# GpSimd's indirect transfers in groups of four, with a wait for the landing between the groups

## What was changed

GpSimd waits, after the fourth of the eight scatters of a segment, for the landing of these four, and does the same after the fourth gather. In segments 2 and 3 it also waits, before the first scatter, until all gathers of the segment before have landed.

```diff
                     pool.wait_ge(s_pos, s + 1)
+                    if s >= 2:
+                        for t in range(TT):
+                            pool.wait_ge(s_gat[t], 2 * 16 * s)
                     for t in range(TT):
                         for j in range(2):
                             nc.gpsimd.indirect_dma_start(
                                 out=xg_dram[s % 2],
                                 out_offset=bass.IndirectOffsetOnAxis(ap=pos[:, s, j, t:t + 1], axis=0),
                                 in_=xn["P"][:, t, :], in_offset=None).then_inc(s_sc[s], 16)
+                        if t == TT // 2 - 1:
+                            pool.wait_ge(s_sc[s], N_SC // 2)
...
                                 out=gat[:, t, j, :], out_offset=None, in_=yg_dram[s % 2],
                                 in_offset=bass.IndirectOffsetOnAxis(ap=ypos[:, s, j, t:t + 1], axis=0)
                                 ).then_inc(s_gat[t], 16)
+                        if t == TT // 2 - 1:
+                            for u in range(TT // 2):
+                                pool.wait_ge(s_gat[u], 2 * 16 * (s + 1))
```

## The program it belongs to

```python
def ffn(x):                                   # 1024 tokens, 8 experts, 2 of them per token, I = 640
    scores = sigmoid(x @ w_router.T)
    w, i = top_k(scores, 2); w = w / w.sum(-1)
    out = sum_e comb[t, e] * ((silu(x @ wg[e].T) * (x @ wu[e].T)) @ wd[e].T)
    return out + sum_j (silu(x @ sg[j].T) * (x @ su[j].T)) @ sd[j].T     # 2 shared experts
def scan(x):                                  # 16 states per channel
    dt, B, C = softplus(xp[:256]), xp[256:272], xp[272:]                 # xp = x @ W_xproj.T
    h = exp(dt * A) * h + dt * B * x;  y = (h * C).sum() + D * x
x = x + 0.5 * ffn(layernorm(x)); x = x + scan(layernorm(x)); x = x + 0.5 * ffn(layernorm(x))
```

## The kernel as it stood

| | before |
|---|---|
| time, median of 3 runs | 579.17 us |
| the profiled execution: its time / its span | 579.79 / 577.8 us |
| PE busy / VectorE busy / GpSimd busy | 530.4 (92%) / 327.5 (57%) / 231.3 (40%) us |
| GpSimd's issues of scatters / of gathers | 32, 31.6 us / 32, 30.8 us |
| granted clock, mean; in slice 32 of 40 (447.8 to 462.3 us) | 0.972; 0.5 |
| SyncE's wait for the scatters of the first segment | 9.6 us |
| DMA share / GB/s, 36 to 42 us | 1.03 / 413 |
| DMA share / GB/s, 454 to 458 us; 458 to 464 us | 0.16 / 66; 0.00 / 1 |
| the last eight gathers: first issue, last issue's end | 553.33, 563.11 us |
| the combine that uses them | from 570.45 us |

### Profiler output for the unedited kernel

One profiled execution on the slowest core, in us unless ns is written; L12 is line 12 of the kernel. 1 busy time (PEld: TensorE's weight loads), 2 busy tenths in 40 slices (PEclk: granted clock), 3 DMA queues, 4 the chain that ended last, 5 costly groups with the idle time before them and its releaser, 6 DMA issues.

```text
span 577.8 us, 11032 instructions
## 1 busy us (share of the span) xinstructions
PE 530.4 (92%) x4356; PEld 426.9 (74%) x4357; DVE 327.5 (57%) x654; ACT 157.8 (27%) x336; POOL 231.3 (40%) x208
## 2 busy tenths in 40 slices
PE   2999999899868999999698899999999699999996
PEld 2999996358838999447695799874478499964695
DVE  3634528122447999985485699999544333222115
ACT  1101122121117444442101744444220011222200
POOL 1050100502216999991542499999106300000050
PEclk9999999999978999999989999999999599999999
DMA  7999794202105455521211544553103110110021
GB/s 231 399 408 363 283 352 156 101 21 63 58 6 149 120 121 148 149 65 57 83 65 37 129 121 122 135 147 83 30 14 90 64 56 21 45 37 19 20 74 45
DMA packets 41988, 67.70 MB, mean 117 GB/s; under 512 B 5040, under 2 KB 24752, under 8 KB 41936
## 3 DMA queue, kind: packets, MB, share of 16 engines
q1 hardware_dynamic: 31344, 44.69, 26.4%
q10 hardware_dynamic: 7024, 12.19, 5.7%
q0 software_dynamic: 3568, 10.10, 5.1%
HBM read 48.74 MB, written 18.22 MB: 116 GB/s over the span
## 4 chain that ended last, share of the span: by engine, by line
PE 60%; POOL 12%; DVE 11%; issue 9%; another core or an unknown queue 4%; ACT 3%; DMA 1%; POOLq 0%; ACTq 0%; DVEq 0%
PE ps L492 26%; PE ps L517 10%; PE ps L507 9%; POOL region L922 8%; PE ps L530 7%; DVE ps L1002 4%; POOL xnt L935 4%; DVE xres L1110 2%; PE ps L541 2%; PE ps L659 2%; PE ps L689 1%; PE ps L648 1%; PE ps L536 1%; PE ps L682 1%
## 5 line engine op out<-in xcount | busy, mean ns | idle before, releaser
L492 PE MATMUL ps<-xt,w_gu 128*128 128x128 f32 x1360 | 165.1, 282 | 8.4 <-ACT xt L746 7.9
L492 PEld LDWEIGHTS ps<-xt,w_gu 128*128 128x128 f32 x1360 | 161.1, 197 | 15.5 <-ACT xt L746 12.0
L957 DVE SCALAR_TENSOR_TENSOR hb<-hb,ps 128x640 f32<-128x640 f32 x68 | 55.5, 816 | 164.3 <-ACT hb L728 151.5
L517 PE MATMUL ps<-w_dn,hb 128*128 128x256 f32 x520 | 121.2, 380 | 0.0
L517 PEld LDWEIGHTS ps<-w_dn,hb 128*128 128x128 f32 x520 | 95.3, 191 | 10.9
L492 PE MATMUL ps<-xnt,w_gu 128*128 128x128 f32 x720 | 91.9, 286 | 7.1 <-issue 6.5
L492 PEld LDWEIGHTS ps<-xnt,w_gu 128*128 128x128 f32 x720 | 88.6, 200 | 11.0 <-issue 9.7
L728 ACT ACTIVATE hb<-ps 128x640 f32<-128x640 f32 x68 | 47.4, 697 | 174.8 <-PE ps L492 119.6
L906 POOL DMA_INDIRECT region<-yg_rows,ypos x32 | 30.8, 962 | 159.3 <-DMA yg_rows<-ob 150.7
L935 POOL TENSOR_TENSOR xnt<-xnt,hh 128x512 f32<-128x512 f32 x64 | 81.7, 1280 | 0.0
L1002 DVE TENSOR_TENSOR_SCAN ps<-ps,region 128x512 f32<-128x512 f32 x64 | 78.2, 1222 | 0.3 <-POOL region L922 0.2
(11 more groups left out here) (102 smaller groups left out, 329.7 us busy)
## 6 DMA issues: line engine op xcount, KB each, us to landing
bcb<-bc_rows SPq DMA_DIRECT2D x22, 512.0 KB, 5.0
region<-bc_rows SPq DMA_DIRECT2D x10, 512.0 KB, 4.8
xg<-xg_rows SPq DMA_DIRECT2D x34, 128.0 KB
w_gu<-in_wg SPq DMA_DIRECT2D x4, 640.0 KB, 13.4
w_gu<-in_wu SPq DMA_DIRECT2D x4, 640.0 KB, 14.4
w_dn<-in_wd SPq DMA_DIRECT2D x4, 640.0 KB, 16.5
w_gu<-in_wg ACTq DMA_DIRECT2D x4, 640.0 KB, 5.2
w_gu<-in_wu ACTq DMA_DIRECT2D x4, 640.0 KB, 6.2
```

Source lines behind the costliest of these rows:

```text
L492: last = nc.tensor.matmul(gup(p)[:, c * P:(c + 1) * P], w_gu4[:, e, k, c * P:(c + 1) * P], x, start=(k == 0), stop=(k == KC - 1))
L517: ins = nc.tensor.matmul(outp(p), hb[:, p, c * P:(c + 1) * P], w_dn4[:, e, c, :], start=(c == 0), stop=(c == IC - 1))
L957: nc.vector.scalar_tensor_tensor(out=h, in0=h, scalar=1.0, in1=gup(p)[:, 0:I], op0=ALU.add, op1=ALU.mult).then_inc(s_a, 1)
```

## On the chip

Run time went down by 3.3%.

| | before | after |
|---|---|---|
| time, median | 579.03 us (4 runs, 577.82 to 580.29) | 560.44 us (4 runs, 559.39 to 562.34) |
| ratio, 95% interval | | 0.9672 (0.9641 to 0.9703): 18.6 us less |
| span of the profiled execution | 577.8 us | 558.3 us |
| granted clock, mean | 0.972 | 0.984 |

The account below looks back on a forecast made before the run. The prediction took the limit to be what other engines do while indirect transfers are sent, not the transfers' data. It summed 579.2 - 7 - 2 - 2 + 3 = 571 us, between 562 and 579.

Parts of the forecast that it names:

- instruction loads that queue behind the indirect transfers: Gather and scatter bursts: the unexplained gaps were read as instruction loads waiting behind GpSimd's indirect transfers; no separate size.
- a pause for the landing lets what waits get through: After every fourth transfer: a landing of 2 to 3 us in which a waiting load gets through.
- Third segment, whose sixteen transfers cost 12.4 us: Third segment, eight gathers and eight scatters: the burst becomes four of about 5 us, 7 of 12.4 us back.
- TensorE would still starve in one of the later bursts: Third segment: PE may still starve in a later burst, so only 7 of 12.4 us were expected back.
- about 9 of the 12.4 us in gaps and the rest to the clock: Third segment, TensorE's gate and up products: about 9 us lost in gaps, the rest to the clock falling afterwards.
- Gathers of the first two segments: First two segments: the pause in the gathers frees ScalarE earlier, 2 us gained in each.
- the last gathers land later: First two segments: the combine needs the last gathers, which land 2 to 3 us later, against ScalarE's gain.
- The second segment's scatter: Scatter of the second segment: the forecast sum has no term for it.
- First scatter: First segment's scatter under full weight traffic: another 5 us of wait brings the first routed tile about 3 us late.
- The last gathers: End of the kernel: sent from 553.3 to 563.1, used from 570.45 on, so their delay is free.

## Looking back

### Why the prediction missed on size and on mechanism

Forecast was 571 us, between 562 and 579; measured 560.44. The direction was right, the gain over twice what was forecast (18.6 us, not 8).

- **The main cause.** While GpSimd sends indirect transfers without a break, TensorE's semaphore updates come late, and in long bursts TensorE itself comes nearly to a stop. Before the change such an update came up to 14.4 us after the products that it reports, in a burst of sixteen transfers; after it, with at most four in a row, 1.3 us at most. The largest part is that burst: the wait that parts it into eight and eight alone gave a ratio of 0.9797, 11.8 us of 579; the whole change gives 0.9672. Twelve extra transfers put where the kernel had none made TensorE's updates 7.4 us late.
- **The mechanism forecast, instruction loads that queue behind the indirect transfers: wrong.** The step took waits without a recorded releaser for loads. Leaving out the overflow code, over which all engines jump just there, changed nothing (ratio 1.0013, 0.9979 to 1.0047) and the updates stayed up to 13.8 us late. The trace before says the same: between 436.7 and 465.6 us it has no packet of an instruction queue at all, while TensorE came nearly to a stop from 446 to 457.6. By the Trainium skill ("Runtime: NRT & Kernel Launch", section "Instruction fetch mechanics") a taken branch out of the loaded window forces a load before execution can go on; no run here shows a cost of it.
- **That a pause for the landing lets what waits get through: right in effect, for another reason.** It need not be the landing. With two small GpSimd operations in place of the waits, 2.2 us long, the kernel took 562.16 us (ratio 0.9688), though at the first scatter the transfers were still in flight.
- **Third segment, whose sixteen transfers cost 12.4 us, forecast 7 back:** 10.5 came back. The step that failed is that TensorE would still starve in one of the later bursts: bursts of four, 4.8 us long, end before the hold does harm. Even eight and eight left TensorE only 0.43 us of gap. The forecast also put about 9 of the 12.4 us in gaps and the rest to the clock; the rows have 6.7 us of gaps. After them, twenty products at a clock of 0.50 took 4.6 us in place of 2.2; the other 3.3 us are in the single products between the gaps. Another 1.9 us was lost to a clock drop just ahead of the burst. It is not the pauses' doing: the same stretch took 21.6 us with such a drop in a kernel without pauses, 20.5 and 22.4 before and after the change.
- **Gathers of the first two segments, forecast 2 us each:** 3.5, and 5.8 together with the scatter that follows the second. That the last gathers land later, which was to eat a part, cost nothing that shows: the pause is 2.5 us, less than the 4.3 us by which the update that ScalarE waits for came late behind the first gathers.
- **The second segment's scatter, put at nothing:** 4.4 us. It lies beside tiles that mix experts, where the chain of waits before named TensorE and "issue" and no unknown queue; the update of the up products was 6.6 us late there, and TensorE's down products were done 7.6 us after the up products, in place of about 2.3. I looked for the burst's harm only where the chain had an unknown wait.
- **First scatter, forecast +3:** 2.0, as the tile waits 2.0 us for its rows; SyncE's wait for the scatters grew from 9.6 to 13.9 us.
- **The last gathers, forecast free:** they are. From the first of them to the end of the span it is 24.5 us before and 24.2 after.
- **The sum.** The terms forecast come to 8 us less. The stretches of the traces have 10.5, 3.5, 5.8 and 4.4 less against 2.0 more, 22.2 us less; with 1.9 of clock and 0.8 elsewhere, 19.5 us of span.

What stays open is where the hold sits. The records have TensorE's products end on time and the updates late, but TensorE's ends are modelled, so the last products of a tile may themselves be late by some microseconds. The recorded starts speak against the whole of it: fifteen later products have started by 445.7 us, behind up products whose update is seen at 457.60. ScalarE's and VectorE's updates in the same bursts are prompt. The Trainium skill ("DMA: Bandwidth & Descriptors", section "SWDGE vs HWDGE vs iDMA") has GpSimd write the descriptors of its transfers into rings in SBUF; this agrees with the hold being the same for rows of 64 bytes and of 1 KB, but no run shows that this writing is what holds TensorE.

### What to carry to other kernels

Where GpSimd sends indirect transfers back to back for more than four or five microseconds while TensorE works, compare the start of each engine that uses TensorE's results with the end of the products: a user that starts microseconds late with a releaser that the profile cannot name, or a TensorE that steps through its products with gaps put down to issue, is the sign. Break the burst after four, with a wait for the landing or with 2 us of other work of GpSimd (two power operations here); that gave 3% for a cost of 2 us. Break it early: behind twelve in a row a break of 1.7 us was not enough. Groups of another size than four, eight, twelve and sixteen were not tried. Count every burst of the kernel, and not only those where the chain of waits names an unknown queue.

### What the runs showed of the hardware

- In a burst of twelve gathers of 64-byte rows TensorE's updates were up to 7.9 us late, in one of twelve gathers of 1 KB rows up to 7.4 us; each gather is issued in 0.95 us with 0.3 us between.
- Four in a row left an update at most 1.9 us late; eight, up to 6.7 us; twelve, up to 12.4; sixteen, up to 14.4. ScalarE's and VectorE's updates in the same bursts stayed within 0.06 us in the trace before.
- The hold begins some 4 to 6 us into a burst (one update 3.8 us in was 1.8 us late, several 4.5 us in were 1.2 us late, others 4.9 and 5.7 us in were prompt). Most held updates come 1 to 2.5 us after the last issue; some get through inside a long burst, as the one at 450.61 us.
- After its first held update TensorE goes on for 0.5 us (the scatters from 101.0 on), about 1 us (the 64-byte rows), 3.6 us (the burst of sixteen) or 5.2 us (a burst of twelve, four gathers and eight scatters, where only the gathers had the pause). Then it does one or a few products, mostly every 0.7 or 1.4 us.
- Once it had starved in the burst of sixteen, its granted clock fell to 0.50 (1.2 GHz) and was 0.58 from 458 to 464 us, just after it resumed.
- Twelve plain transfers of 128 KB from GpSimd, 0.55 us of issue each, showed no hold in their 6.5 us (the update 4.5 us in was 0.04 us late).
